# The first chunks of a graph layer: halves of 4 KB rows, loads in the order of use, smaller batches of the layer norm

## The chip, the cores and the metric

The kernel runs on one core of one Trainium2 chip. The metric is device time in microseconds of one execution; a run's time is the median of its executions. The kernel before takes 748.63 us (three executions, 748.61 to 749.05). Times inside an execution come from a hardware profile of one execution and count from the start of its span. "MB" is a million bytes throughout.

## What is computed

A graph layer on 8192 nodes with 128 features, all in float32:

```
def _layernorm(x, axis=-1, eps=1e-05):
    m = jnp.mean(x, axis=axis, keepdims=True)
    v = jnp.var(x, axis=axis, keepdims=True)
    return (x - m) / jnp.sqrt(v + eps)
...
    h = jnp.maximum(_layernorm(x, axis=-1), 0.0)
    neigh = adj @ h
    x = x + h @ W_self.T + neigh @ W_neigh.T + b
```

`adj` is a dense 8192 x 8192 matrix (268 MB), `x` is 8192 x 128 (4.2 MB), and the two weights are 128 x 128. Nearly all the arithmetic is `adj @ h`.

## The kernel before, in words

The product `adj @ h` is done in 256 chunks. A chunk is a block of `adj` of 128 x 2048 floats (1.05 MB), laid out on the host so that each partition reads one row of 8 KB. To keep float32 precision, each operand is split in two parts that TensorE takes at full rate: ScalarE (ACT) copies the chunk to `a_hi` (line 215), VectorE (DVE) subtracts to get `a_lo` (line 307), and TensorE (PE) makes three products of four 128x512 matmuls each: `h_hi` by `a_hi` (line 420), `h_lo` by `a_hi` (423) and `h_hi` by `a_lo` (429). The text calls these hi(c), lo(c) and the three groups of chunk c. Twelve matmuls make a chunk.

`h` comes from `x` in tiles of 128 nodes. For each tile DVE takes statistics and folds them (`gather`, lines 318 and 322). For each batch of tiles DVE adds epsilon (328), ACT takes a root (`root`, 220), and DVE inverts it with a Newton step, six small instructions (`invert`, 335 to 345). For each group of four tiles ACT writes the normalised `h` (223) and its high part `h_hi` (236; `normalise`), and DVE the low part `h_lo` (351). In the first half of the program (chunks 0 to 127) chunk c uses tile c // 2, so a new tile is due every two chunks and a new group every eight.

Each engine works through its own list in order. The tables `BATCHES`, `GATHER` and `X_AT` say behind which chunk a batch is loaded, a tile gathered, a root taken. SyncE (SP) issues the loads in the order in which they are written: a batch of `x`, chunk 0 in four pieces of 128x512 (rows of 2 KB), a batch of `x`, then the chunks with further batches of `x` between them. There are five buffers `raw`, three `a_hi` and two `a_lo`: the load of chunk c waits for lo(c-5), hi(c) for PE to finish chunk c-3, and lo(c) for PE to finish chunk c-2. ACT issues the loads of the weights and the bias at the start. PE first runs matmuls on zeros (lines 469 and 471) while the first data is on its way.

## Time and profile before

| | |
|---|---|
| median of three executions | 748.63 us |
| the profiled execution, its own time | 748.97 us |
| its span | 747.2 us |
| PE busy | 737.3 us (99%) |
| DVE busy | 652.9 us (87%) |
| ACT busy | 564.5 us (76%) |
| read from memory | 277 MB, 376 GB/s over the span |

PE's busy time is modelled from pipelined instructions and hides short waits, so the starts of its instructions say more than its share. The mean of the granted TensorE clock is 0.997 of full speed. The span can be read as two parts: a start of some 50 us, in which the engines wait for one another, and a steady rest.

### The profile page before, as it was taken

The numbers are of one execution on the slowest core, as the hardware profiler recorded it, in microseconds if no ns is written. First come the engines' busy times: TensorE is split into PE (matmuls) and PEld (weight loads), VectorE is DVE, ScalarE is ACT, GpSimd is POOL, SyncE is SP. The second block draws the span as 40 slices with busy tenths as digits, with TensorE's granted clock in tenths as the row PEclk, the third lists the DMA queues.
The fourth block names the chain that finished last, engine by engine and source line by source line (L and its number), as shares of the span: only waits on it lengthen the run. The fifth ranks groups of instructions, "written<-read, shape, count | busy, mean of one in ns | idle before, by whom it ended". The sixth has DMA issues, their size and how long they took to land.

```text
span 747.2 us, 8435 instructions
## 1 busy us (share of the span) xinstructions
PE 737.3 (99%) x3260; PEld 606.8 (81%) x3260; DVE 652.9 (87%) x517; ACT 564.5 (76%) x448; POOL 9.0 (1%) x21
## 2 busy tenths in 40 slices
PE   7999999999999999999999999999999999999998
PEld 5678888888888888888888888888888888888886
DVE  5899999999999999988988888888888888888875
ACT  5877788878777888877877677777777777777773
POOL 0000000000000000000000000000000000000000
PEclk9999999999999999999999999999999999999999
DMA  8999999999999999999999999999999999999990
GB/s 330 403 378 407 393 383 418 375 420 378 411 407 380 423 365 410 379 393 385 403 380 393 371 370 394 394 363 375 386 376 386 380 369 381 373 394 358 379 379 37
DMA packets 42855, 281.69 MB, mean 377 GB/s; under 512 B 4992, under 2 KB 5504, under 8 KB 10176
## 3 DMA queue, kind: packets, MB, share of 16 engines
q1 hardware_dynamic: 41184, 277.10, 94.9%
q0 software_dynamic: 1200, 3.93, 1.3%
q8 instruction: 25, 0.41, 0.2%
q10 hardware_dynamic: 432, 0.13, 0.1%
q14 instruction: 14, 0.11, 0.0%
HBM read 276.96 MB, written 4.19 MB: 376 GB/s over the span
## 4 chain that ended last, share of the span: by engine, by line
PE 94%; DVE 2%; DMA 1%; ACT 1%; SPq 1%; issue 0%; DVEq 0%; ACTq 0%
PE bank L429 30%; PE bank L420 30%; PE bank L423 30%; DVE a_lo L307 2%; DMA raw<-adj_in 1%; PE bank L440 1%; ACT a_hi L215 1%; PE bank L463 0%; PE bank L447 0%; PE bank L461 0%; PE bank L445 0%; PE bank L462 0%; PE bank L446 0%; SPq L157 0%; SPq L173 0%; ACT h L223 0%
## 5 line engine op out<-in xcount | busy, mean ns | idle before, releaser
L307 DVE TENSOR_TENSOR a_lo<-raw,a_hi 128x2048 fp32r<-128x2048 f32 x255 | 582.1, 2289 | 77.6 <-PE bank L429 67.2
L215 ACT CAST a_hi<-raw 128x2048 fp32r<-128x2048 f32 x255 | 487.0, 1915 | 163.1 <-PE bank L429 149.0
L420 PE MATMUL bank<-a_hi,h_hi 128*128 128x512 f32 x1020 | 274.8, 391 | 2.8 <-ACT a_hi L215 2.8
L429 PE MATMUL bank<-a_lo,h_hi 128*128 128x512 f32 x1024 | 275.2, 391 | 1.1 <-DVE a_lo L307 0.9
L423 PE MATMUL bank<-a_hi,h_lo 128*128 128x512 f32 x1020 | 273.7, 390 | 0.0
L429 PEld LDWEIGHTS bank<-a_lo,h_hi 128*128 128x128 f32 x1024 | 192.3, 188 | 43.4 <-DVE a_lo L307 3.4
L423 PEld LDWEIGHTS bank<-a_hi,h_lo 128*128 128x128 f32 x1020 | 192.1, 188 | 40.2
L420 PEld LDWEIGHTS bank<-a_hi,h_hi 128*128 128x128 f32 x1020 | 190.1, 188 | 42.1 <-issue 2.4
L223 ACT ACTIVATE h<-base,shift,rstd 128x128 f32<-128x128 f32 x128 | 52.8, 483 | 2.6 <-DVE shift L345 2.6
L318 DVE BATCH_NORM_STATS2 moments<-base 128x6 f32<-128x128 f32 x64 | 17.8, 286 | 2.3 <-DMA base<-x_in 2.3
L198 POOL DMA_DIRECT2D out<-strip_sb x15 | 8.3, 551 | 709.8 <-DVE strip_sb L367 709.8
L351 DVE TENSOR_TENSOR h_lo<-h,h_hi 128x512 fp32r<-128x512 f32 (+2 forms) x17 | 11.1, 652 | 1.9 <-ACT h L223 1.9
L322 DVE BATCH_NORM_AGGREGATE mean_var<-moments 128x2 f32<-128x6 f32 x64 | 11.0, 179 | 2.0
L367 DVE SCALAR_TENSOR_TENSOR strip_sb<-bank,bias_col,strip_sb 128x512 f32<-128x512 f32 x15 | 11.2, 744 | 0.0
L361 DVE TENSOR_TENSOR ht_lo<-bank,ht_hi 128x512 fp32r<-128x512 f32 x16 | 11.0, 684 | 0.0
L356 DVE TENSOR_TENSOR n_lo<-bank,n_hi 128x512 fp32r<-128x512 f32 x15 | 10.3, 684 | 0.0
L236 ACT CAST h_hi<-h 128x512 fp32r<-128x512 f32 x15 | 9.3, 621 | 0.5
L440 PEld LDWEIGHTS bank<-identity,h 128*128 128x128 f32 x64 | 7.9, 139 | 2.1
L440 PE MATMUL bank<-identity,h 128*128 128x128 f32 x64 | 9.6, 272 | 0.0
L257 ACT CAST ht_hi<-bank 128x512 fp32r<-128x512 f32 x16 | 9.4, 585 | 0.0
L251 ACT CAST n_hi<-bank 128x512 fp32r<-128x512 f32 x15 | 8.7, 579 | 0.0
L469 PE MATMUL bank<-a_lo 128*128 128x512 f32 x14 | 5.2, 546 | 1.5 <-DVE a_lo L298 1.5
(51 smaller groups left out, 90.8 us busy)
## 6 DMA issues: line engine op xcount, KB each, us to landing
raw<-adj_in SPq DMA_DIRECT2D x255, 1024.0 KB, 7.1
strip_sb<-x_t_in SPq DMA_DIRECT2D x16, 256.0 KB, 7.2
out<-strip_sb POOLq DMA_DIRECT2D x15, 256.0 KB, 6.8
base<-x_in SPq DMA_DIRECT2D x7, 512.0 KB, 8.5
raw<-adj_in SPq DMA_DIRECT2D x4, 256.0 KB, 6.4
base<-x_in SPq DMA_DIRECT2D x2, 256.0 KB, 5.0
out<-strip_sb SPq DMA_DIRECT2D x2, 128.0 KB, 1.8
w<-w_t_in ACTq DMA_DIRECT2D x2, 64.0 KB, 3.8
```

Of the source, the lines that this page charges most:

```text
L215: nc.scalar.copy(a_hi[:, c % HI, :], raw[:, c % RAW, :]).then_inc(hi_ready, 1)
L223: return nc.scalar.activation(place, base[:, t, :], ACT.Relu, bias=shift[:, t:t + 1], scale=rstd[:, t:t + 1])
L307: nc.vector.tensor_tensor(a_lo[:, c % LO, :], raw[:, c % RAW, :], a_hi[:, c % HI, :].bitcast(F32), ALU.subtract).then_inc(lo_ready, 1)
L318: stats = nc.vector.bn_stats(moments[:, t, :], base[:, t, :])
L322: stats = nc.vector.bn_aggr(mean_var[:, t, :], moments[:, t, :])
L351: nc.vector.tensor_tensor(h_lo[:, a:b, :], h[:, stage, first:first + b - a, :], h_hi[:, a:b, :].bitcast(F32), ALU.subtract).then_inc(h_lo_ ...
L361: nc.vector.tensor_tensor(ht_lo[:], work[:], ht_hi[:].bitcast(F32), ALU.subtract).then_inc(ht_lo_ready, 1)
L367: nc.vector.scalar_tensor_tensor(out=slot, in0=work[:], scalar=bias_col[:], in1=slot, op0=ALU.add, op1=ALU.add).then_inc(out_ready, 1)
L420: nc.tensor.matmul(bank[:], h_hi[:, tile, :], a_hi[:, c % HI, n * BANK:(n + 1) * BANK], start=first, stop=False)
L423: nc.tensor.matmul(bank[:], h_lo[:, tile, :], a_hi[:, c % HI, n * BANK:(n + 1) * BANK], start=False, stop=False)
L429: mm = nc.tensor.matmul(bank[:], h_hi[:, tile, :], a_lo[:, c % LO, n * BANK:(n + 1) * BANK], start=False, stop=last)
L440: mm = nc.tensor.transpose(work[:, t * P:(t + 1) * P], h[:, q % STAGES, t, :], identity[:])
```

## The change

SP's list at the start changes. Chunks 0 and 1 are each loaded in two halves (128x1024, rows of 4 KB) in place of chunk 0 in four pieces and chunk 1 whole. Batches of `x` come later and are smaller: `BATCHES` has four batches of four tiles, then batches of eight (before: two of four, then eight), and each stands ahead of the chunk named in `X_AT`. The loads of the weights and the bias go from the head of ACT's list to SP's list behind chunk 60, and their split from chunks 40 and 41 to 80 and 81.

Ahead of the change, SP's list at the start of the program (names are destination and source):

```order
L157 DMA base<-x_in 128x512
L173 DMA raw<-adj_in 128x512 x4
L157 DMA base<-x_in 128x512
L163 DMA raw<-adj_in 128x2048
L157 DMA base<-x_in 128x1024
L163 DMA raw<-adj_in 128x2048 x4
L157 DMA base<-x_in 128x1024
```

After it, the same place:

```order
L161 DMA base<-x_in 128x512
L177 DMA raw<-adj_in 128x1024 x4
L161 DMA base<-x_in 128x512
L167 DMA raw<-adj_in 128x2048 x3
L161 DMA base<-x_in 128x512
L167 DMA raw<-adj_in 128x2048 x4
L161 DMA base<-x_in 128x512
```

The batch of eight tiles that stood ahead of chunk 2 is gone from there; four tiles of it stand behind chunk 4, the others behind chunk 8.

`gather`, `add_eps` and `invert` follow the new tables. DVE's list from lo(3) on, before (the rows with `moments`, `mean_var` are a gather, from `guess` to `shift` an invert):

```order
L307 TENSOR_TENSOR a_lo<-raw,a_hi 128x2048
L318 BN_STATS moments<-base 128x6 x2
L322 BN_AGGR mean_var<-moments 128x2 x2
L307 TENSOR_TENSOR a_lo<-raw,a_hi 128x2048
L318 BN_STATS moments<-base 128x6
L322 BN_AGGR mean_var<-moments 128x2
L335 RECIPROCAL guess<-std 128x4
L337 TENSOR_TENSOR scratch<-var_eps,guess 128x4
L339 TENSOR_TENSOR scratch<-scratch,guess 128x4
L341 TENSOR_SCALAR scratch<-scratch 128x4
L343 TENSOR_TENSOR rstd<-guess,scratch 128x4
L345 SCALAR_TENSOR_TENSOR shift<-mean_var,rstd 128x4
```

After, again from lo(3) on:

```order
L309 TENSOR_TENSOR a_lo<-raw,a_hi 128x2048
L323 BN_STATS moments<-base 128x6
L327 BN_AGGR mean_var<-moments 128x2
L333 TENSOR_SCALAR var_eps<-mean_var 128x4
L309 TENSOR_TENSOR a_lo<-raw,a_hi 128x2048
L340 RECIPROCAL guess<-std 128x4
L342 TENSOR_TENSOR scratch<-var_eps,guess 128x4
L344 TENSOR_TENSOR scratch<-scratch,guess 128x4
L346 TENSOR_SCALAR scratch<-scratch 128x4
L348 TENSOR_TENSOR rstd<-guess,scratch 128x4
L350 SCALAR_TENSOR_TENSOR shift<-mean_var,rstd 128x4
L309 TENSOR_TENSOR a_lo<-raw,a_hi 128x2048
```

Behind lo(3) one tile is gathered where there were two, none behind lo(4) where there was one; the invert stays behind lo(4), ahead of lo(5).

On ACT the root of the second batch and the normalising of the second group (`h`, `h_hi`) stand among the high parts as follows, from hi(3) on; before:

```order
L215 CAST a_hi<-raw 128x2048 x3
L220 ACTIVATE std<-var_eps 128x4
L215 CAST a_hi<-raw 128x2048
L223 ACTIVATE h<-base,shift,rstd 128x128 x4
L236 CAST h_hi<-h 128x512
L215 CAST a_hi<-raw 128x2048 x6
```

(the first row is hi(2) to hi(4)) and after, where the first row is hi(3) and hi(4):

```order
L218 CAST a_hi<-raw 128x2048 x2
L223 ACTIVATE std<-var_eps 128x4
L218 CAST a_hi<-raw 128x2048 x2
L226 ACTIVATE h<-base,shift,rstd 128x128 x4
L239 CAST h_hi<-h 128x512
L218 CAST a_hi<-raw 128x2048 x4
```

The normalising moves from behind hi(5) to behind hi(6). The first group is normalised as one tile, one tile and two tiles (before: one and three). PE takes chunk 0 in two halves, each with its three products, and chunk 1 by halves of its first product; its work on zeros is 13 matmuls of 512 columns in place of 14 of 512 and 10 of 256. The core of the diff:

```diff
-BATCHES = [(0, 4), (4, 8)] + [(a, a + 8) for a in range(8, TILES, 8)]
-GATHER = {1: (4, 6), 2: (6, 8), 3: (8, 10)}
+BATCHES = [(0, 4), (4, 8), (8, 12), (12, 16)] + [(a, a + 8) for a in range(16, TILES, 8)]
+GATHER = {1: (4, 5), 2: (5, 7), 3: (7, 8), 5: (8, 9), 6: (9, 10), 8: (10, 11), 9: (11, 12),
+          11: (12, 13), 12: (13, 14), 14: (14, 15), 15: (15, 16)}
+GATHER.update({17 + 3 * (n // 2) + n % 2: (16 + n, 17 + n) for n in range(8)})
...
-X_AT = {1: 2} | {max(4, 2 * BATCHES[i][0] - 27): i for i in range(3, len(BATCHES))}
+X_AT = {2: 1, 5: 2, 9: 3, 13: 4} | {2 * BATCHES[i][0] - 21: i for i in range(5, len(BATCHES))}
+CONSTS_AT = 60
+HALVED = 2
...
             load_x(0)
-            for n in range(PIECES):
-                piece = slice(n * BANK, (n + 1) * BANK)
-                sp.dma_start(raw[:, 0, piece], adj[0, :, piece]).then_inc(piece_loaded[n], 16)
-            load_x(1)
-            for c in range(1, CHUNKS):
-                load_chunk(c)
+            for n in range(2 * HALVED):
+                half = slice(n % 2 * CHUNK // 2, (n % 2 + 1) * CHUNK // 2)
+                sp.dma_start(raw[:, n // 2, half], adj[n // 2, :, half]).then_inc(half_loaded[n], 16)
+            for c in range(HALVED, CHUNKS):
                 if c in X_AT:
                     load_x(X_AT[c])
+                load_chunk(c)
+                if c == CONSTS_AT:
+                    sp.dma_start(w[:, 0, :], w_t[0:D, :]).then_inc(consts_loaded, 16)
...
             root(0)
-            split_piece(0)
-            split_piece(1)
+            split_half(0)
             act.wait_ge(norm_ready, 1)
             normal(h_hi[:, 0, :], 0).then_inc(h_hi_ready, 1)
             normal(h[:, 0, 0, :], 0).then_inc(h_ready, 1)
-            split_piece(2)
-            split_piece(3)
-            split_hi(1)
-            for t in range(1, PER):
+            split_half(1)
+            split_half(2)
+            normal(h_hi[:, 1, :], 1).then_inc(h_hi_ready, 1)
+            normal(h[:, 0, 1, :], 1).then_inc(h_ready, 1)
+            split_half(3)
+            split_hi(2)
+            for t in range(2, PER):
...
-                    if c == GATHERED[i] + 2:
+                    if c == GATHERED[i] + 1:
                         root(i)
-                if c < FIRST and c % 8 == 5 and c // 8 + 1 < GROUPS:
+                if c < FIRST and c % 8 == 6 and c // 8 + 1 < GROUPS:
                     normalise(c // 8 + 1)
...
-                    if c == GATHERED[i] + 2:
+                    if c == GATHERED[i] + 1:
                         invert(i)
-                if c < FIRST and c % 8 == 6 and c // 8 + 1 < GROUPS:
+                if c < FIRST and c % 8 == 7 and c // 8 + 1 < GROUPS:
                     g = c // 8 + 1
```

## Rows read from the trace of the kernel before

**Rows 1.** Timeline, steady part: start us, us, engine, line, operation, tiles, count, [idle before].

```profile
46.10 1.07 PE L429 MATMUL bank<-a_lo,h_hi 128*128 128x512 f32 x4
...
48.82 1.07 PE L429 MATMUL bank<-a_lo,h_hi 128*128 128x512 f32 x4
...
51.74 1.19 PE L429 MATMUL bank<-a_lo,h_hi 128*128 128x512 f32 x4
...
52.77 1.08 PE L420 MATMUL bank<-a_hi,h_hi 128*128 128x512 f32 x4
```

**Rows 2.** Chain of waits up to 56 us: start us, us, what.

```profile
5.23 11.16 DMA raw<-adj_in
...
16.42 1.91 ACT a_hi L215
...
18.35 2.29 DVE a_lo L307
...
28.09 1.66 ACT h L223 x4
...
32.22 2.29 DVE a_lo L307
...
37.77 1.21 PE bank L429 x4
```

**Rows 3.** Timeline: ACT takes chunk 1, then chunk 5.

```profile
12.65 1.90 ACT L215 CAST a_hi<-raw 128x2048 fp32r<-128x2048 f32 x1 [2.38 <-DMA raw<-adj_in]
...
23.89 1.92 ACT L215 CAST a_hi<-raw 128x2048 fp32r<-128x2048 f32 x1 [0.47 <-DMA raw<-adj_in]
```

**Rows 4.** Busy time by stretch; the last number is GB/s of all DMA.

```profile
2.00:8.00 6.00, 5.86 (x24) 4.68 (x22) 3.12 (x16) 2.27 (x4) 0.00 (x0) 1.00 0.91 263
8.00:12.00 4.00, 2.92 (x10) 1.87 (x11) 2.10 (x4) 2.27 (x5) 0.00 (x0) 1.00 1.03 428
```

**Rows 5.** DMA of 22 to 23 us: packets by size.

```profile
DMA packets 102, 0.43 MB, mean 430 GB/s; under 512 B 10, under 2 KB 10, under 8 KB 89
```

**Rows 6.** Timeline of DVE's small work, and two low parts back to back.

```profile
34.85 0.66 DVE L351 TENSOR_TENSOR h_lo<-h,h_hi 128x512 fp32r<-128x512 f32 x1
...
35.43 2.29 DVE L307 TENSOR_TENSOR a_lo<-raw,a_hi 128x2048 fp32r<-128x2048 f32 x1
...
40.24 0.29 DVE L318 BATCH_NORM_STATS2 moments<-base 128x6 f32<-128x128 f32 x1
...
40.66 2.27 DVE L307 TENSOR_TENSOR a_lo<-raw,a_hi 128x2048 fp32r<-128x2048 f32 x1
...
43.47 4.49 DVE L307 TENSOR_TENSOR a_lo<-raw,a_hi 128x2048 fp32r<-128x2048 f32 x2
...
48.30 0.17 DVE L335 RECIPROCAL guess<-std 128x8 f32<-128x8 f32 x1
...
49.40 4.49 DVE L307 TENSOR_TENSOR a_lo<-raw,a_hi 128x2048 fp32r<-128x2048 f32 x2
```

**Rows 7.** Timeline: ACT normalises the second group; the low part that waits for it.

```profile
28.09 1.66 ACT L223 ACTIVATE h<-base,shift,rstd 128x128 f32<-128x128 f32 x4 [2.28 <-DVE shift L345]
...
29.77 0.62 ACT L236 CAST h_hi<-h 128x512 fp32r<-128x512 f32 x1
...
32.22 2.29 DVE L307 TENSOR_TENSOR a_lo<-raw,a_hi 128x2048 fp32r<-128x2048 f32 x1 [1.54 <-ACT a_hi L215]
```

**Rows 8.** Timeline: PE at the start.

```profile
8.91 0.73 PE L477 MATMUL bank<-a_hi,h_hi 128*128 128x512 f32 x2 [1.04 <-ACT h_hi L223]
...
14.70 1.38 PE L420 MATMUL bank<-a_hi,h_hi 128*128 128x512 f32 x4 [2.03 <-ACT a_hi L215]
...
15.88 1.91 PE L423 MATMUL bank<-a_hi,h_lo 128*128 128x512 f32 x4
...
17.59 1.69 PE L429 MATMUL bank<-a_lo,h_hi 128*128 128x512 f32 x4
```

**Rows 9.** Busy time of one stretch; the granted clock is third from the end.

```profile
15.50:18.50 3.00, 3.00 (x9) 2.33 (x8) 2.64 (x7) 2.64 (x3) 0.00 (x0) 0.50 1.01 423
```

More of the change, by code:

```diff
@@ L37 @@
 SLOTS = 3
-PIECES = 4
 HALF = BANK // 2
@@ L474, in _ @@
             pe.wait_ge(h_hi_ready, 1)
[L475 to L481 removed]
+            for half in ((0, 1), (2, 3)):
+                pe.wait_ge(hi_ready, half[0] // 2 + 1)
+                for n in half:
+                    nc.tensor.matmul(psum[n][:], h_hi[:, 0, :], a_hi[:, 0, n * BANK:(n + 1) * BANK],
+                                     start=True, stop=False)
+                pe.wait_ge(h_lo_ready, 1)
+                for n in half:
+                    nc.tensor.matmul(psum[n][:], h_lo[:, 0, :], a_hi[:, 0, n * BANK:(n + 1) * BANK],
+                                     start=False, stop=False)
+                pe.wait_ge(lo_ready, half[0] // 2 + 1)
+                for n in half:
+                    mm = nc.tensor.matmul(psum[n][:], h_hi[:, 0, :], a_lo[:, 0, n * BANK:(n + 1) * BANK],
+                                          start=False, stop=False)
@@ new lines, in _ @@
+            mm.then_inc(chunk_used, 1)
+            pe.wait_ge(hi_ready, 3)
+            for n in range(4):
+                if n == 2:
+                    pe.wait_ge(hi_ready, 4)
+                nc.tensor.matmul(psum[4 + n][:], h_hi[:, 0, :], a_hi[:, 1, n * BANK:(n + 1) * BANK],
+                                 start=True, stop=False)
+            for n in range(4):
+                nc.tensor.matmul(psum[4 + n][:], h_lo[:, 0, :], a_hi[:, 1, n * BANK:(n + 1) * BANK],
+                                 start=False, stop=False)
@@ L483, in _ @@
+            low(1, [(0, psum[4 + n], True, False) for n in range(4)])
             pe.wait_ge(identity_ready, 1)
-            for c in range(1, CHUNKS):
+            for c in range(HALVED, CHUNKS):
                 if c < FIRST:
                     t, e = ORDER[c]
-                    if e == 0 and t == 1:
-                        pe.wait_ge(h_hi_ready, 2)
-                        pe.wait_ge(h_lo_ready, 2)
+                    if e == 0 and t in (1, 2):
+                        pe.wait_ge(h_hi_ready, t + 1)
+                        pe.wait_ge(h_lo_ready, t + 1)
```

98 lines of the change are left out of this document (45 added, 53 removed).

## The prediction

> **What bounds the kernel now.** I read the page first and then asked where PE's regular beat begins. PE is busy for 99% of the span, but that time is modelled, so I went by the starts of its instructions. In the steady part the third product of a chunk starts 2.72 us behind that of the chunk before where nothing waits (46.10 to 48.82 us), and 2.92 us where a low part comes late (51.74 us, chunk 12) [rows 1]. That is the last such delay: from 55 us to the last chunk the view of waits has none for PE. So the rest of the program is a fixed length of PE work, and the change can only move the moment at which PE enters its beat. Chunk 13 begins at 52.77 us [rows 1]. With a beat of 2.72 us that is as if PE had started chunk 0 at 52.77 - 13 x 2.72 = 17.4 us and never waited. Its first real product starts at 8.91 us [rows 8], so the start of the program costs 8.5 us of waiting.
>
> The chain of waits tells who causes it [rows 2]. Up to 16.42 us it is the load of chunk 2; then ACT makes hi(2), and at 18.35 us DVE begins lo(2). From there the chain runs over DVE's list, with one excursion at 28.09 us: DVE's inverse is late for ACT, ACT normalises the second group ahead of hi(6), and DVE waits for hi(6) until 32.22 us. At 37.77 us the chain joins PE, which then has one more short wait, for lo(12) at 51.74 us. lo(12) starts at 49.40 us and takes 2.29 us [rows 6], so it ends at 51.69 us. The bound at the start is thus, in this order, the loads until chunk 2, then DVE from lo(2) to lo(12), which is 51.69 - 18.35 = 33.34 us.
>
> **The change part by part.**
>
> *Loads.* Before chunk 2 can land, less must be read. Up to and with chunk 1 the kernel before reads two batches of `x` (0.26 MB each), two chunks (1.05 MB each) and the weights (0.13 MB), 2.75 MB, and ACT takes chunk 1 at 12.65 us. From chunk 1 (12.65 us) to chunk 5 (23.89 us) [rows 3] come four chunks and the batch of eight tiles, 4.72 MB in 11.24 us, so 0.42 MB per us. After the change chunk 2 is complete with 3.67 MB: the batch of eight (0.52 MB) no longer stands ahead of it and the weights are gone. That is 0.92 MB more than before had at 12.65 us, and at 0.42 MB per us chunk 2 lands at 12.65 + 2.18 = 14.83 us, if the first 2.75 MB move no faster than now. This is the upper bound. From 2 to 8 us, where the loads of 2 KB rows and the weights run, DMA moves 263 GB/s; from 8 to 12 us, with 4 KB and 8 KB rows, 428 [rows 4]. The shortfall is 0.165 x 6 = 0.99 MB, or 2.3 us at 0.42. If the halves lose none of it, chunk 2 lands at 14.83 - 2.3 = 12.5 us, the lower bound. A transfer of just this shape, 128 rows of 4 KB, makes 89 - 10 of the 102 packets between 22 and 23 us, and the rate there is 430 GB/s [rows 5]; but that stream is long under way, and the slow stretch holds the very first transfers too, which stay. I take the middle, 13.7 us. ACT then needs 18.35 - 16.42 = 1.93 us [rows 2] until lo(2) can begin: 15.6 us in place of 18.35, a gain of 2.7 us (1.6 to 3.9).
>
> By the Trainium skill, DMA: Bandwidth & Descriptors, section Bandwidth, transfers should be batched to 1 MiB or more, and its table falls from 341 GB/s at 1 MB to 138 at 64 KB. That speaks against loading chunk 1 in halves, and by it the halves would gain little, which gives the upper bound above; the rate of rows 5 disagrees with it for 0.5 MB in a full queue. No row shows it for the first transfers of a program.
>
> PE's work on chunks 0 and 1 is 24 matmuls of 2.72 / 12 = 0.227 us, 5.4 us. Started no earlier than now, at 8.91 us [rows 8], it ends at 14.4 us, ahead of 15.6. In the new list the first tile's `h_hi` stands behind one half's split (about 1.0 us, half of the 1.9 of a chunk [rows 3]) and not behind two landings, so the start is more likely earlier. This part is hidden under the load of chunk 2 and costed at nothing; the cover is about 1 us.
>
> *DVE from lo(2) to lo(12).* The ten low parts between stay. Two of them back to back take 4.49 us, that is 2.2 us each behind the other [rows 6]. A gathered tile costs 40.66 - 40.24 = 0.42 us [rows 6]. In this stretch the old tables gather 11 tiles (two each behind lo(2) and lo(3), one each behind lo(4) to lo(9) and lo(11)), the new ones 8 (two behind lo(2), one each behind lo(3), lo(5), lo(6), lo(8), lo(9), lo(11)): 3 x 0.42 = 1.26 us less. Both have two inverts and one full `h_lo`. The low part of tiles 2 and 3 moves into the stretch: a group of four costs 35.43 - 34.85 = 0.58 us [rows 6], two tiles some 0.35 us. The wait of 1.54 us for hi(6) [rows 7] goes, since hi(6) now stands ahead of the normalising. What is late next is hi(7): ACT gets chunk 6 four chunks and a batch (4.46 MB, 10.6 us) behind chunk 2, at 24.3 us, ends hi(6) at 26.2, normalises until 28.5 (from 28.09 to 29.77 + 0.62 is 2.3 us [rows 7]) and ends hi(7) at 30.4, when DVE has been free for about 0.3 us. Sum: 33.34 - 1.26 + 0.35 - 1.54 + 0.3 = 31.2 us. lo(12) ends at 15.6 + 31.2 = 46.8 us, 4.9 us earlier than before.
>
> *DVE from lo(12) to lo(17).* Before, nothing waits here. The new tables put more in: tiles gathered behind lo(12), lo(14) and lo(15) (1.26 us), the third group's `h_lo` (0.58), and the extra invert that the batch of four needs (49.40 - 48.30 = 1.10 us, [rows 6]), all ahead of lo(17). With five low parts that is 11.0 + 2.9 = 14.0 us. ACT normalises the third group between hi(14) and hi(15), 2.3 us, for which DVE stands some 0.4 us, as at lo(7). PE's beat for five chunks is 13.6 us. So DVE falls back by 14.4 - 13.6 = 0.8, of which 0.1 us is slack at lo(12): 0.7 us lost. From lo(17) on a chunk with a tile costs DVE 2.62 us and one without 2.2, under the 2.72 us of PE, and inverts come every sixteen chunks again; I cost the rest at nothing, covered by the 0.1 to 0.5 us that DVE gains per chunk.
>
> *The rest.* The later loads of `x` stand six chunks further down SP's list than before, ahead of the load of a chunk c that goes out when lo(c-5) is done; the gather that waits for them stands behind lo(c+2), seven chunks or 19 us later. Weights and bias behind chunk 60 are 0.13 MB, 0.3 us of DMA; a chunk takes 1.05 / 0.42 = 2.5 us of the beat of 2.72, so two chunks make that up, and they are needed at chunk 80. Both at nothing; uncovered, the first would cost DVE the lateness of a batch, the second 0.3 us. The work on zeros ends about 1.5 us earlier, which is wanted, since PE's first product can come earlier.
>
> Sum: 4.9 - 0.7 = 4.2 us. Against the profiled execution's own 748.97 us (its span of 747.2 and 1.8 us around it) that is 744.8; it lies 0.34 us above the median of 748.63, so the median comes to 744.4 us.
>
> **The rivals.**
>
> *The halves bring nothing beyond the missing bytes.* Chunk 2 lands at 14.8 us, the gain falls by 1.1 to 3.1 us, and the time is 745.5. For it: the first transfers of a program are slow whatever their shape. Against it: the rate of the 4 KB rows [rows 5]. The Trainium skill's rule on batching, cited above, would give this time too.
>
> *The head runs at the full rate.* Chunk 2 lands at 12.5 us, gain 5.4, time 743.2. For it: 430 GB/s with rows of 4 KB [rows 5], and the weights no longer share that stretch. Against it: the stretch from 2 us on holds the first batch of `x` too, whose rows of 2 KB stay.
>
> *DVE becomes the bound through the smaller batches.* Over chunks 12 to 32 DVE has 20 low parts (44 us), 13 tiles (5.5), two inverts (2.2) and three `h_lo` (1.7), 53.4 of 54.4 us of PE's beat. If each of the three normalisings in there makes DVE wait 0.4 us, and each low part takes its full 2.29 us and not 2.2, that is 1.2 + 1.8 = 3.0 us against 1.0 of slack: 1.3 us more than the 0.7 counted, and the time 745.7. To bring the gain under 1.5 us it would take more than twice that; 747 to 749 then.
>
> *Slower: PE's clock.* Before, PE stands still for 2.03 us ahead of 14.70 us, and shortly after it has begun again the granted clock is 0.50, the lower of its two levels (1.2 GHz), from 15.5 to 18.5 us [rows 8, 9]; a group of four then takes 17.59 - 15.88 = 1.71 us, a chunk 5.13. By the Trainium skill, TensorE: Matmul & The Clock Gate, section on the clock gate, the throttled state is the default and activity releases it. The new program gives PE less work on zeros, and again gaps in its first chunks. One such spell costs nothing here: chunk 2 may end 2 to 3 us late before DVE, which needs its buffer for lo(4), notices. It decides if the clock stays low from a first product at 8.9 us, as now [rows 8], until T: PE is then at chunk (T - 8.9) / 5.13, and its beat starts from T - 2.72 (T - 8.9) / 5.13. That is over 17.4 us, and the kernel slower, from T = 27 us on; at 33 us it is 20.2, 2.8 us more than before, 751.4.
>
> **How the numbers follow.** My forecast, with chunk 2 landing between 13.0 and 14.4 us, holds 0.53; the halves that bring nothing 0.20 and the full rate 0.13; DVE as the bound 0.10, of which 0.06 with a gain under 1.5 us; the clock 0.04. A measurement of this kernel tells some 0.2% (1.5 us) from no change. So faster 0.90, the same 0.06, slower 0.04. The range goes from a little under the full rate to a little above the DVE case, 742.8 to 746.4 us.
>
> **What would show it.** Right: ACT takes chunk 2 near 13.7 us and DVE begins lo(2) 1.9 us later; lo(12) ends 31 us after that; no wait of 1.5 us for hi(6); chunk 13 starts on PE near 47.8 us and chunk 18 near 62.1 us, from where 2.72 us per chunk. Wrong: DMA again near 260 GB/s from 2 to 8 us; PE waiting for low parts behind chunk 18; a low granted clock behind 20 us; waits of DVE for a batch of `x`.

## The result and the profile after

The changed kernel takes 746.29 us, the median of eight executions (745.48 to 747.71), beside 748.57 us for the kernel before in the same runs. The ratio is 0.9972, with a 95% interval of 0.9961 to 0.9982: by the medians it is faster by 2.28 us (2.1 us by the ratio), about half of the 4.2 us that were forecast, and the time lies near the upper end of the range. The profiled execution took 746.38 us; its span is 744.6 us.

To say where the time went, the two programs are measured against PE's own beat. The third product of a chunk starts 1.81 us into its chunk in the steady part, and a chunk takes 2.72 us, so the **lateness** of chunk c is the start of its third product less 2.72 c less 1.81. It is the moment at which PE would have begun had it never waited, and every wait of PE raises it. Before, at chunk 12, it is 51.74 - 32.64 - 1.81 = 17.29 us [rows 1].

| lateness, us | chunk 2 | chunk 5 | chunk 8 | chunk 12 | chunk 15 | chunk 16 | chunk 17 | chunk 18 and later |
|---|---|---|---|---|---|---|---|---|
| before | 13.72 | 14.91 | 17.09 | 17.29 | 17.43 | 17.43 | 17.43 | 17.43 |
| after | 11.42 | 12.56 | 12.72 | 13.27 | 13.39 | 14.09 | 14.66 | 14.84 |

At chunk 12 the change is 4.0 us ahead. At chunk 18 it is 2.59 us ahead, and this stays to the end of the program: the profiled execution is 748.97 - 746.38 = 2.59 us shorter. So 4.0 us of the 4.9 us forecast at lo(12) had arrived, and 1.4 us of them went between chunk 14 and chunk 18.

The first lines of the page of after; PE's busy time went from 737.3 to 735.9 us, the other engines' stayed:

```profile
span 744.6 us, 8423 instructions
...
PE 735.9 (99%) x3249; PEld 604.1 (81%) x3249; DVE 653.0 (88%) x524; ACT 564.4 (76%) x449; POOL 9.0 (1%) x21
```

The timeline of after, with the columns of [rows 1], from three engines; it answers to [rows 1, 3, 6, 7 and 8]:

```profile
7.82 0.73 PE L484 MATMUL bank<-a_hi,h_hi 128*128 128x512 f32 x2 [0.96 <-ACT h_hi L226]
...
14.39 1.90 ACT L218 CAST a_hi<-raw 128x2048 fp32r<-128x2048 f32 x1 [1.63 <-DMA raw<-adj_in]
...
16.32 2.29 DVE L309 TENSOR_TENSOR a_lo<-raw,a_hi 128x2048 fp32r<-128x2048 f32 x1 [1.89 <-ACT a_hi L218]
...
16.43 1.15 PE L428 MATMUL bank<-a_hi,h_hi 128*128 128x512 f32 x4 [1.04 <-ACT a_hi L218]
...
44.86 1.20 PE L437 MATMUL bank<-a_lo,h_hi 128*128 128x512 f32 x4 [0.20 <-DVE a_lo L309]
...
45.14 2.27 DVE L309 TENSOR_TENSOR a_lo<-raw,a_hi 128x2048 fp32r<-128x2048 f32 x1
...
45.20 1.92 ACT L218 CAST a_hi<-raw 128x2048 fp32r<-128x2048 f32 x1 [1.84 <-DMA raw<-adj_in]
...
47.69 1.92 ACT L218 CAST a_hi<-raw 128x2048 fp32r<-128x2048 f32 x1 [0.57 <-DMA raw<-adj_in]
...
47.72 1.07 PE L437 MATMUL bank<-a_lo,h_hi 128*128 128x512 f32 x4
...
49.51 1.65 ACT L226 ACTIVATE h<-base,shift,rstd 128x128 f32<-128x128 f32 x4
...
53.65 2.29 DVE L309 TENSOR_TENSOR a_lo<-raw,a_hi 128x2048 fp32r<-128x2048 f32 x1 [1.00 <-ACT a_hi L218]
...
62.71 1.21 PE L437 MATMUL bank<-a_lo,h_hi 128*128 128x512 f32 x4 [0.28 <-DVE a_lo L309]
...
63.76 1.09 PE L428 MATMUL bank<-a_hi,h_hi 128*128 128x512 f32 x4
```

PE's first product comes 1.1 us earlier than in [rows 8]. ACT takes chunk 2 at 14.39 us, where before it took it at 16.42 us, and PE waits 1.04 us for it. lo(2) starts at 16.32 us and lo(12) at 45.14 us. Then come the lines that matter: ACT stands idle for 1.84 us before chunk 13 (at 45.20 us) and for 0.57 us before chunk 14 (47.69 us), both times for the load (before, it waited for PE there, see the part on DVE from lo(12) to lo(17) below); it normalises the third group behind hi(14), from 49.51 us on, and DVE waits 1.00 us for hi(15), until 53.65 us. Third products come late after that, chunk 17's by a last 0.28 us, and chunk 18 starts on PE at 63.76 us.

Busy time by stretch, after; the columns are PE, PEld, DVE, ACT and POOL, then granted clock, DMA's share and GB/s. The first two answer to [rows 4], the third to [rows 9]:

```profile
2.00:8.00 6.00, 5.04 (x14) 3.65 (x13) 3.18 (x16) 1.89 (x5) 0.00 (x0) 1.00 0.95 287
8.00:12.00 4.00, 3.84 (x14) 2.14 (x14) 2.73 (x4) 3.22 (x6) 0.00 (x0) 1.00 1.04 372
15.50:18.50 3.00, 2.06 (x8) 1.42 (x8) 2.18 (x1) 2.97 (x5) 0.00 (x0) 1.00 1.00 419
8.00:50.00 42.00, 39.49 (x163) 29.55 (x164) 37.80 (x55) 32.51 (x31) 0.00 (x0) 1.00 1.02 416
40.00:50.00 10.00, 9.80 (x44) 7.76 (x43) 9.76 (x15) 7.51 (x6) 0.00 (x0) 1.00 1.02 422
```

From 2 to 8 us DMA moves 287 GB/s in place of 263, and from 8 to 12 us less than before, 372 in place of 428. The granted clock is 1.00 where it was 0.50. From 8 to 50 us DMA's share is 1.02, and between 40 and 50 us, where ACT takes chunks 12 to 14, it is still full.

The chain of waits of after, in its three parts (start us, us, what), answers to [rows 2]:

```profile
2.12 7.84 DMA raw<-adj_in
...
14.04 10.96 DMA raw<-adj_in
25.02 1.91 ACT a_hi L218
26.94 1.56 ACT h L226 x4
...
51.71 1.91 ACT a_hi L218
53.65 2.29 DVE a_lo L309
...
60.36 2.31 DVE a_lo L309
62.71 1.21 PE bank L437 x4
```

The load path reaches further down than before: a load holds the chain until chunk 6 is taken at 25.02 us, and then ACT with the second group. From 30.99 to 44.86 us it runs over DVE's list, ACT holds it again at 51.71 us with hi(15), and it joins PE for good at 62.71 us, with the third product of chunk 17. Behind 70 us PE waits for nothing until its last tile, as before.

### The profile page after: what moved, and what is told of

It is laid out like the page before. It is cut to its first block, busy times and chain, and to the rows that moved or that the text cites. A ratio compares the mean times of both kernels' runs of the same rounds, so it can differ in the third digit from the quotient of the medians.

```text
span 744.6 us, 8423 instructions
## 1 busy us (share of the span) xinstructions
PE 735.9 (99%) x3249; PEld 604.1 (81%) x3249; DVE 653.0 (88%) x524; ACT 564.4 (76%) x449; POOL 9.0 (1%) x21
## 4 chain that ended last, share of the span: by engine, by line
PE 92%; DVE 3%; DMA 3%; ACT 1%; issue 0%; SPq 0%; DVEq 0%; ACTq 0%
PE bank L437 30%; PE bank L428 29%; PE bank L431 29%; DMA raw<-adj_in 3%; DVE a_lo L309 2%; PE bank L448 1%; ACT a_hi L218 1%; PE bank L470 0%; PE bank L454 0%; PE bank L471 0%; PE bank L469 0%; PE bank L455 0%; PE bank L453 0%; ACT a_hi L212 0%; ACT h L226 0%
## 5 line engine op out<-in xcount | busy, mean ns | idle before, releaser
L223 ACT ACTIVATE std<-var_eps 128x8 f32<-128x8 f32 (+1 forms) x10 | 2.1, 208 | 13.4 <-DVE var_eps L333 13.4
```

## The experiments

Four sets ran, on a chip each, every set beside the kernel before. A time is a median of five or more executions; the ratio is to the kernel before on the same chip, with its 95% interval. Two sets also held the changed kernel itself, since the effects looked for are under a microsecond and one profile is of one execution. Lateness is worked out as above, from each kernel's profiled execution. The kernels are named, in the order in which they come: rows_2k (1), halves_contig, contig_again and head_contig (2), consts_first, c1_whole and x_early (3), short_warm (4), norm2_early and x4_late (5), gather_early (6), contig_norm2 and best (7).

| kernel | time, us | ratio | ACT takes chunk 2, us | lateness at chunk 12 | at chunk 18 |
|---|---|---|---|---|---|
| the change, first runs | 746.29 | 0.9972 (0.9961 to 0.9982) | 14.39 | 13.27 | 14.84 |
| the change again (set 2) | 745.75 | 0.9964 (0.9952 to 0.9976) | 13.84 | 12.73 | 13.87 |
| the change again (set 4) | 746.23 | 0.9966 (0.9954 to 0.9979) | 13.76 | 12.62 | 14.29 |

The two repeats:

> The changed kernel itself, on one chip with the three kernels beside it. Lateness of a chunk is the start of its third product on PE less 2.72 us per chunk and 1.81 us; the profile of the change shows 11.4 at chunk 2, 13.3 at chunk 12, 14.8 at chunk 18 (before: 17.4). Expected: the same within 0.5 us, time near 746.4.

> The changed kernel, beside the other three on one chip. Expected: chunk 2 taken at 13.8 to 14.5 us, lateness 13.9 to 14.9 at chunk 18, time 745.7 to 746.5.

ACT takes chunk 2 at 13.8 us in both, 0.6 us earlier than in the first profile, and from chunk 12 to chunk 18 1.1 and 1.7 us are lost. The loss behind chunk 12 thus belongs to the kernel. Chunk 2 differs between executions: four kernels below (norm2_early, x4_late, gather_early, short_warm) have the same loads up to it, and over these seven profiles ACT takes it between 13.76 and 14.54 us, 14.15 us in the mean.

**1. The length of the rows.** Each half in two transfers of 2 KB rows:

```diff
-                sp.dma_start(raw[:, n // 2, half], adj[n // 2, :, half]).then_inc(half_loaded[n], 16)
+                for m in range(2):
+                    part = slice(n % 2 * CHUNK // 2 + m * BANK, n % 2 * CHUNK // 2 + (m + 1) * BANK)
+                    sp.dma_start(raw[:, n // 2, part], adj[n // 2, :, part]).then_inc(half_loaded[n], 16)
```

> Base is the changed kernel (746.3 us; ACT takes chunk 2 at 14.4 us in its profile). Only the row length is undone: each half of chunks 0 and 1 comes as two loads with rows of 2 KB; order, bytes and all other work stay. Theory A (the row length is what sped up the first loads): DMA from 2 to 8 us falls from 287 towards the 263 GB/s of before, chunk 2 is taken about 0.5 to 1 us later (15 us or more), time about 0.5 to 1 us longer, near 747. Theory B (the first loads are slow whatever their rows; only the bytes ahead of chunk 2 count): chunk 2 within 0.3 us of 14.4, time within 0.5 us of 746.3.

746.99 us, ratio 0.9974 (0.9964 to 0.9985), chunk 2 at 14.72 us. The same stretch as above, in this kernel:

```profile
2.00:8.00 6.00, 4.29 (x13) 3.05 (x11) 2.42 (x15) 1.18 (x3) 0.00 (x0) 1.00 0.82 232
```

The first rows are slower, 232 GB/s, and chunk 2 comes 0.33 us later than in the first profile of the change and 0.9 us later than in its repeats. The ratio cannot be told from that of the first runs; beside the repeats, on other chips, it is some 0.7 us worse by the ratio. No run of the change stood on this chip, so the two theories cannot be decided between. The length of the rows was worth up to a microsecond, not the 2.3 us that the best case of the prediction gave to it and the weights.

**2. Where the halves lie in memory.** The halves of chunks 0 and 1 come from an array of their own, in which each half is one contiguous block; in `adj` a half row of 4 KB is followed by 4 KB of the other half. Only the host's layout of the input differs, and with it the array from which the halves come.

```diff
-                sp.dma_start(raw[:, n // 2, half], adj[n // 2, :, half]).then_inc(half_loaded[n], 16)
+                sp.dma_start(raw[:, n // 2, half], head[n, :, :]).then_inc(half_loaded[n], 16)
```

> Base is the changed kernel. The four halves of chunks 0 and 1 are laid out by the host one behind the other, so that each is 0.52 MB in one piece with rows of 4 KB, where now each row of 4 KB is read at a pitch of 8 KB. Theory A (the pitch of the half rows slows the first loads): DMA from 2 to 8 us rises from 287 towards 400 GB/s, chunk 2 is taken 1 to 1.5 us earlier (near 13 us), time about 1 us shorter, if the loads of chunks 13 to 15 don't take it back. Theory B (the first loads of a program are slow whatever their place): 280 to 300 GB/s, chunk 2 at 14.2 to 14.6 us, time within 0.5 us of 746.3.

745.37 us, ratio 0.9949 (0.9937 to 0.9962); chunk 2 at 13.32 us. It ran once more in set 4, beside the change on one chip:

> The changed kernel with the four halves contiguous, as in the run of that kernel before, now beside the changed kernel on one chip. Theory A (the pitch of 8 KB slows them): chunk 2 0.5 to 1.1 us earlier than the changed kernel's in this set, time 0.6 to 1.3 us shorter. Theory B (the difference of the first set was one of chips or executions): both within 0.4 us.

745.19 us, ratio 0.9952 (0.9938 to 0.9966). Here are the two kernels of set 4. The change, timeline of ACT and DVE:

```profile
13.76 1.90 ACT L218 CAST a_hi<-raw 128x2048 fp32r<-128x2048 f32 x1 [2.07 <-DMA raw<-adj_in]
...
53.13 2.29 DVE L309 TENSOR_TENSOR a_lo<-raw,a_hi 128x2048 fp32r<-128x2048 f32 x1 [1.13 <-ACT a_hi L218]
```

and by stretch:

```profile
2.00:8.00 6.00, 4.87 (x15) 3.22 (x13) 3.78 (x17) 2.44 (x6) 0.00 (x0) 1.00 0.93 315
8.00:12.00 4.00, 3.36 (x13) 2.36 (x14) 3.00 (x5) 3.48 (x5) 0.00 (x0) 1.00 1.01 376
```

With contiguous halves, timeline:

```profile
13.20 1.90 ACT L218 CAST a_hi<-raw 128x2048 fp32r<-128x2048 f32 x1 [1.63 <-DMA raw<-adj_in]
...
52.76 2.29 DVE L309 TENSOR_TENSOR a_lo<-raw,a_hi 128x2048 fp32r<-128x2048 f32 x1 [1.30 <-ACT a_hi L218]
```

and by stretch:

```profile
2.00:8.00 6.00, 5.30 (x16) 3.57 (x14) 3.76 (x17) 2.52 (x6) 0.00 (x0) 1.00 0.94 336
8.00:12.00 4.00, 3.46 (x14) 2.37 (x15) 3.05 (x4) 3.34 (x5) 0.00 (x0) 1.00 1.01 405
```

Chunk 2 comes 0.56 us earlier, the DMA rate is higher in both stretches, and the medians differ by 1.0 us (746.23 and 745.19), with ranges that do not meet (745.97 to 747.05, and 744.97 to 745.85); the two profiled executions differ by 0.54 us (745.97 and 745.43). Over all profiles the two do not overlap: chunk 2 comes between 12.89 and 13.62 us in the five profiles with contiguous halves, and between 13.76 and 14.54 us in the seven named above. So this layout is faster, by some 0.9 us at chunk 2. That the gap between the half rows is what costs is not shown: the halves also come from another array, and with chunk 1 read in whole rows, without a gap (c1_whole, below), chunk 2 comes no earlier than in the change. If it is the gap, it is that in chunk 0.

The first two batches of `x`, too, from contiguous blocks (their rows of 2 KB then lie side by side) bring nothing more that can be measured:

```diff
-                sp.dma_start(base[:, a:b, :], x[:, a:b, :]).then_inc(x_loaded[i], 16)
+                source = x_head[i, :, :, :] if i < 2 else x[:, a:b, :]
+                sp.dma_start(base[:, a:b, :], source).then_inc(x_loaded[i], 16)
```

> The changed kernel with all loads ahead of chunk 2 contiguous in memory: the four halves, and the first two batches of x, whose rows of 2 KB lie 32 KB apart now. Theory A (the pitch of rows slows the first loads): chunk 2 is taken 0.3 us or more earlier than with contiguous halves alone, at 12.5 us or before, 2 to 8 us at 350 GB/s or more. Theory B (the first loads are slow whatever their place in memory, and differ between executions): chunk 2 at 12.9 to 13.8 us, as with the halves alone, time within 0.4 us of that kernel's.

745.27 us, ratio 0.9952 (0.9940 to 0.9965); chunk 2 at 13.02 us.

**3. Bytes, weights and the halves of chunk 1.** Three kernels change what stands in the queue ahead of chunk 2. The weights and the bias back at the head of ACT's list, as before the change:

```diff
+            act.dma_start(w[:, 0, :], w_t[0:D, :]).then_inc(consts_loaded, 16)
+            act.dma_start(w[:, 1, :], w_t[D:2 * D, :]).then_inc(consts_loaded, 16)
+            act.dma_start(bias_col[:], bias).then_inc(consts_loaded, 16)
```

> Base is the changed kernel. Weights and bias are again loaded from the head of ACT's list, as before the change; all else stays. Theory A (their 0.13 MB and small rows cost the first loads): chunk 2 is taken 0.3 to 0.8 us later than 14.4, time 0.3 to 0.8 us longer. Theory B (they only fill gaps): chunk 2 within 0.2 us, time within 0.4 us of 746.3.

746.45 us, ratio 0.9966 (0.9953 to 0.9978), chunk 2 at 14.24 us: no difference from the change. Moving them to chunk 60 brought nothing that can be measured.

Chunk 1 in one transfer, both of its halves waiting for it:

```diff
-            for n in range(2 * HALVED):
+            for n in range(2):
...
+            sp.dma_start(raw[:, 1, :], adj[1, :, :]).then_inc(half_loaded[2], 16)
```

> The changed kernel with chunk 1 loaded whole, in rows of 8 KB that lie one behind the other; ACT still takes it in two halves, both of which wait for the whole. Theory A (the pitch of the half rows slows the first loads, halves of chunk 1 among them): DMA from 2 to 8 us rises, chunk 2 is taken 0.3 to 0.7 us earlier than 14.4 us, time 0.3 to 0.7 us shorter than the changed kernel's. Theory B (only chunk 0 and the very first transfers are slow): chunk 2 within 0.2 us of 14.4, time within 0.3 us, though chunk 1 on PE ends up to 1 us later, hidden under the load of chunk 2.

745.76 us, ratio 0.9961 (0.9948 to 0.9973), beside 745.75 us for the change on the same chip. Chunk 2 is taken at 13.94 us, beside 13.84. Reading chunk 1 whole, which also takes the gap out of its rows, neither gains nor loses. The Trainium skill, DMA: Bandwidth & Descriptors, section Bandwidth, has a table, taken with loads issued from GpSimd, that falls from 341 GB/s at 1 MB to 138 at 64 KB. By it one transfer of 1 MB should do better than two of half that size; this pair, issued from SyncE, shows neither better nor worse.

Two batches of four tiles (0.52 MB) ahead of chunk 2:

```diff
-X_AT = {2: 1, 5: 2, 9: 3, 13: 4} | {2 * BATCHES[i][0] - 21: i for i in range(5, len(BATCHES))}
+X_AT = {2: 1, 13: 4} | {2 * BATCHES[i][0] - 21: i for i in range(5, len(BATCHES))}
...
+                if c == 2:
+                    load_x(2)
+                    load_x(3)
```

> The changed kernel with the third and fourth batch of x (0.52 MB together) loaded ahead of chunk 2, where the kernel before had its batch of eight; all else stays. Theory A (the bytes ahead of chunk 2 set the start of DVE's chain): chunk 2 is taken 0.52 / 0.42 = 1.25 us later, at 15.6 us, lateness at chunk 12 1.25 us more (14.5), and since the loads of chunks 5 to 15 then have nothing ahead of them but chunks, ACT's waits there get no longer; time 0.6 to 1.2 us longer than the changed kernel's. Theory B (the queue is full until chunk 15, so only the bytes up to chunk 15 count, and those are the same): lateness at chunk 18 and time within 0.3 us of the changed kernel's.

747.01 us (eleven executions, 746.05 to 748.90), ratio 0.9979 (0.9970 to 0.9987): 1.26 us more than the change on the same chip. By the prediction's rate the bytes are 0.52 / 0.42 = 1.25 us. That the two agree so closely is in part luck: in the profiled execution chunk 2 comes 2.09 us later than in the change's on this chip, and chunk 18 1.82 us later (lateness 15.69 and 13.87). So the bytes ahead of chunk 2 are worth 1.3 to 2 us, of the 3.1 us that lie between the change and the kernel before on this chip; no run takes the rest apart. The profiled execution, of 748.54 us, shows something besides. PE in its timeline:

```profile
17.97 2.05 PE L431 MATMUL bank<-a_hi,h_hi 128*128 128x512 f32 x4 [2.90 <-ACT a_hi L221]
...
21.52 1.91 PE L440 MATMUL bank<-a_lo,h_hi 128*128 128x512 f32 x4
```

and a stretch of it:

```profile
18.00:20.00 2.00, 2.00 (x5) 1.63 (x6) 2.00 (x1) 1.97 (x4) 0.00 (x0) 0.50 1.03 434
```

Chunk 2 is taken at 15.93 us, PE stands still for 2.90 us, and then the granted clock is 0.50, the lower of its two levels. Between chunk 2 and chunk 3 the lateness rises from 14.27 to 15.42 us, and it stays there until chunk 16. But none of this is left at the end. lo(17) on DVE, and the third product of chunk 17, which starts when it is done (61.26 + 2.29 = 63.55 us):

```profile
61.26 2.29 DVE L312 TENSOR_TENSOR a_lo<-raw,a_hi 128x2048 fp32r<-128x2048 f32 x1
...
63.61 1.20 PE L440 MATMUL bank<-a_lo,h_hi 128*128 128x512 f32 x4
```

DVE waited for nothing of PE's on the way: from the start of lo(2) to that of lo(17) it took 43.40 us here and 43.67 in the change on this chip. So PE would have waited for lo(17) without the spell too, and the spell cost nothing at the end.

This execution loses more behind chunk 18: the lateness goes from 15.69 to 16.59 us at chunks 31 to 33 and to 16.99 by chunk 89. At the first place it is again ACT's normalising behind a chunk that came late, here chunk 30, for which DVE waits at lo(31):

```profile
99.77 2.29 DVE L312 TENSOR_TENSOR a_lo<-raw,a_hi 128x2048 fp32r<-128x2048 f32 x1 [1.71 <-ACT a_hi L221]
```

**4. The work on zeros.** One matmul on zeros in place of 13:

```diff
-            for n in range(13):
+            for n in range(1):
```

> The changed kernel with one matmul on zeros at the start of PE in place of 13, so that its clock is still on its lower level at the first products. Theory A (a spell at half clock in the first chunks is hidden, since PE waits for chunk 2 there): a chunk takes 5.1 us on PE until the clock rises, chunk 1 ends up to 2 or 3 us later, lateness at chunk 12 and the time within 0.4 us of the changed kernel's. Theory B (PE then enters its beat late): lateness at chunk 18 over 15.5, time 1 us or more longer, up to 2 us more than before if the clock stays low until 33 us.

745.81 us, ratio 0.9964 (0.9951 to 0.9976), chunk 2 at 14.54 us: no loss beside the runs of the change. PE in the timeline:

```profile
7.62 1.22 PE L484 MATMUL bank<-a_hi,h_hi 128*128 128x512 f32 x2 [5.37 <-ACT h_hi L226]
...
15.01 1.07 PE L437 MATMUL bank<-a_lo,h_hi 128*128 128x512 f32 x4
...
16.59 1.16 PE L428 MATMUL bank<-a_hi,h_hi 128*128 128x512 f32 x4 [0.52 <-ACT a_hi L218]
```

Two matmuls take 1.22 us, where they take 0.73 us in the change. All of chunk 0 runs slowly, but PE still waits 0.52 us for chunk 2. Slow matmuls cost nothing while the loads are the bound. The granted clock stands at 1.00 all the while:

```profile
8.00:9.00 1.00, 1.00 (x3) 0.43 (x3) 0.63 (x2) 1.00 (x1) 0.00 (x0) 1.00 1.00 322
```

so the rate of these first matmuls has to be read from their durations. A second run shows the same: in rows_2k PE stands still for 2.25 us before its first product, the first matmuls again take 1.22 us for two, the granted clock is 0.50, and PE still waits 0.91 us for chunk 2.

```profile
9.00:10.00 1.00, 1.00 (x3) 0.44 (x3) 0.58 (x3) 0.94 (x1) 0.00 (x0) 0.50 1.05 393
```

**5. The loss behind chunk 12.** Two kernels take the wait for hi(15) away in different ways. In one, ACT normalises the third group behind hi(12), not behind hi(14):

```diff
-                if c < FIRST and c % 8 == 6 and c // 8 + 1 < GROUPS:
-                    normalise(c // 8 + 1)
+                for g in range(1, GROUPS):
+                    if c == (12 if g == 2 else 8 * g - 2):
+                        normalise(g)
```

> Base is the changed kernel. ACT normalises the third group behind hi(12) and not behind hi(14); DVE's list and all loads stay. Theory A (DVE's wait of 1.00 us for hi(15), the normalising standing between two late loads, is lost to the end): that wait goes to 0.2 us or less, chunk 18 starts on PE 0.6 to 1.0 us earlier than 63.8, time 0.6 to 1.0 us shorter, near 745.5. Theory B (DVE's list, with the extra invert ahead of lo(17), is late anyway, or the load of chunk 15 is): chunk 18 within 0.3 us of 63.8, time within 0.4 us of 746.3.

745.26 us, ratio 0.9950 (0.9938 to 0.9963). DVE behind lo(14) in this kernel; lo(15) follows its gather at once:

```profile
52.12 0.29 DVE L324 BATCH_NORM_STATS2 moments<-base 128x6 f32<-128x128 f32 x1
...
52.54 2.27 DVE L310 TENSOR_TENSOR a_lo<-raw,a_hi 128x2048 fp32r<-128x2048 f32 x1
```

The lateness goes from 13.21 us at chunk 12 to 13.68 us at chunk 18: 0.5 us are lost, not the 1.57, 1.14 and 1.67 us of the three profiles of the change. In the other kernel only a load moves, the batch of eight tiles from ahead of chunk 13 to ahead of chunk 16:

```diff
-X_AT = {2: 1, 5: 2, 9: 3, 13: 4} | {2 * BATCHES[i][0] - 21: i for i in range(5, len(BATCHES))}
+X_AT = {2: 1, 5: 2, 9: 3, 16: 4} | {2 * BATCHES[i][0] - 21: i for i in range(5, len(BATCHES))}
```

> The changed kernel with the batch of eight tiles that stands ahead of chunk 13 (0.52 MB) moved behind chunk 15; its first tile is gathered behind lo(17). Theory A (DVE's wait of 1.0 us for hi(15) comes from the loads: chunks 13 and 14 land late, and ACT's normalising behind hi(14) passes that on): ACT takes chunk 14 up to 1.25 us earlier, or when PE frees its buffer, the wait for hi(15) falls to 0.3 us or less, lateness from chunk 12 to 18 grows by 0.5 to 0.8 and not 1.1 to 1.6, time 0.6 to 0.9 us shorter than the changed kernel's. Theory B (ACT's list alone makes it: 1.9 + 2.3 + 1.9 us for hi(14), the normalising and hi(15) against two beats of 5.4): the wait stays at 0.8 to 1.0 us, time within 0.4 us.

745.26 us, ratio 0.9953 (0.9941 to 0.9966), 0.97 us less than the change on the same chip, though the executions overlap (744.45 to 746.55, and 745.97 to 747.05). ACT takes chunks 13 and 14, and DVE lo(15), as follows:

```profile
44.33 1.91 ACT L218 CAST a_hi<-raw 128x2048 fp32r<-128x2048 f32 x1 [0.57 <-DMA raw<-adj_in]
...
46.81 1.92 ACT L218 CAST a_hi<-raw 128x2048 fp32r<-128x2048 f32 x1 [0.57 <-DMA raw<-adj_in]
...
52.77 2.29 DVE L309 TENSOR_TENSOR a_lo<-raw,a_hi 128x2048 fp32r<-128x2048 f32 x1 [0.16 <-ACT a_hi L218]
```

ACT's wait before chunk 13 is 0.57 us, where it was 1.84 in the first profile of the change: 1.27 us, the bytes of the batch. Chunk 14 is taken 0.88 us earlier than in the first profile of the change (chunk 2 only 0.21 us earlier), the wait for hi(15) falls from 1.00 to 0.16 us, and from chunk 12 to chunk 18 0.72 us are lost (13.22 to 13.94). ACT's work is unchanged here, so the batch of `x` in front of chunk 13 is one cause of the wait, and ACT's normalising behind the late chunk is the other: either of them moved takes it away. What stays, 0.5 to 0.7 us, is lost with hardly a wait for hi(15). The prediction's 0.7 us had 0.4 us of that wait in it, so that it put DVE's list alone at 0.3 us.

**6. Less work on DVE's list ahead of lo(12).** The second batch's four tiles are all gathered behind lo(1), while DVE waits for chunk 2, and the root and the invert follow behind chunk 3:

```diff
-GATHER = {1: (4, 5), 2: (5, 7), 3: (7, 8), 5: (8, 9), 6: (9, 10), 8: (10, 11), 9: (11, 12),
+GATHER = {1: (4, 8), 5: (8, 9), 6: (9, 10), 8: (10, 11), 9: (11, 12),
...
-                    if c == GATHERED[i] + 1:
+                    if c == max(GATHERED[i] + 1, 3):
```

(the last edit stands twice, for `root` and for `invert`)

> The changed kernel with the four tiles of the second batch gathered behind lo(1), while DVE waits for chunk 2 anyway (1.89 us before lo(2) in the profile of the change), and its root and inverse behind chunk 3; three tiles, 1.26 us, leave DVE's list behind lo(2) and lo(3). Theory A (from lo(2) on DVE's list is the only bound until chunk 18): lateness 1.0 to 1.3 us less than the changed kernel's at chunks 5 to 12, and as much less at chunk 18, time 1.0 us shorter. Theory B (hi(15) is bound by the landing of chunk 14 and by ACT's normalising behind it, not by DVE): lateness 0.8 to 1.3 us less at chunks 5 to 12, but DVE's wait for hi(15) grows from 1.0 to 2 us or more, and at chunk 18 and in the time less than 0.4 us is left of it.

746.03 us, ratio 0.9961 (0.9948 to 0.9973). DVE's list between lo(2) and lo(12) is shorter by three gathers, 1.26 us, yet the lateness still rises by 1.86 us from chunk 2 to chunk 12 (11.00 to 12.86), as in the change (1.85). DVE waits instead:

```profile
18.94 2.29 DVE L309 TENSOR_TENSOR a_lo<-raw,a_hi 128x2048 fp32r<-128x2048 f32 x1 [0.41 <-ACT a_hi L218]
...
30.58 2.29 DVE L309 TENSOR_TENSOR a_lo<-raw,a_hi 128x2048 fp32r<-128x2048 f32 x1 [0.83 <-ACT a_hi L218]
```

lo(3) waits for ACT 0.41 us and lo(7) 0.83 us, 1.24 in all. ACT normalises tiles before each of the two, hi(3) and hi(7), and in front of the second stands a wait for the load of chunk 6: ACT and the loads stand right behind DVE in this stretch. Neither theory held: the lateness at chunks 5 to 12 did not fall by a microsecond, and DVE's wait for hi(15) stayed at 1.12 us.

**7. Versions that beat both.** The edits of the contiguous halves (2) and of the normalising behind hi(12) (5) together:

> The changed kernel with both edits that brought something: halves of chunks 0 and 1 contiguous in memory, and the third group normalised behind hi(12). Theory A (the two losses lie one behind the other, the landing of chunk 2 and ACT's list between chunks 14 and 15, and add up): lateness 12.2 at chunk 12 and 12.7 at chunk 18, time 2.1 us under the changed kernel's, near 744.2. Theory B (with the earlier start the loads of chunks 13 to 16, in a queue that is full from the start, become the bound): ACT waits for each of chunks 13 to 16, lateness 13.2 or more at chunk 18, time 745 or more.

744.40 us, ratio 0.9945 (0.9933 to 0.9958), 1.35 us less than the change on the same chip. And this with (6) and the invert of the fourth batch at chunk 19:

```diff
+ROOT_AT = {i: max(c + 1, 3) for i, c in GATHERED.items()} | {3: 19}
...
-                    if c == GATHERED[i] + 1:
+                    if c == ROOT_AT[i]:
```

> The changed kernel with four edits: contiguous halves, the third group normalised behind hi(12), the second batch gathered behind lo(1), and the fourth batch's root and inverse behind chunk 19 and not 16. Theory A (load of chunk 2, DVE's list and ACT's normalising follow one another as bounds, and each edit takes off its share): against the kernel with the first two edits (744.4 us; lateness 9.9 at chunk 2, 11.8 at chunk 12, 12.3 at chunk 18) 1.0 us less at chunk 12 and 1.2 less at chunk 18, time near 743.3. Theory B (the loads of chunks 13 to 18 bound it once PE is that early): ACT waits for each of them, DVE waits for ACT there, lateness at chunk 18 still 12 or more, time within 0.4 us of 744.4.

744.45 us (744.18 to 744.86), ratio 0.9941 (0.9928 to 0.9955). The lateness is 12.50 us at chunk 12 and 12.50 us at chunk 18: nothing is lost between them. 0.4 us come back at chunks 64 and 65 (12.51 to 12.91), where ACT normalises behind hi(62) and DVE waits for hi(63):

```profile
183.12 2.29 DVE L311 TENSOR_TENSOR a_lo<-raw,a_hi 128x2048 fp32r<-128x2048 f32 x1 [1.51 <-ACT a_hi L219]
```

Theory A's 743.3 us were not reached. Chunk 2 came at 13.62 us in this profile and at 12.89 in that of the two edits, so the profiles do not say what the two further edits are worth up to chunk 12. The two kernels cannot be told apart in time; both are some 4.5 us under the kernel before. The executions of the second lie within 0.7 us.

## Why the prediction was half right

**What bounds the kernel.** That only the start can move, and that all of its gain reaches the end, held: the 2.59 us at chunk 18 are the 2.59 us of the profiled executions. The order of the bounds, loads and then DVE, held in part. From lo(2) to lo(14) DVE waits for nothing but 0.04 us at lo(7). But the loads do not fall behind as a bound: DMA's share is 1.02 from 8 to 50 us, ACT waits for the loads of chunks 6, 9, 10, 13 and 14 (0.55 to 1.84 us), and in (6) DVE's list could be shortened without any gain.

**Loads.** The term put chunk 2 at 13.7 us, the middle of its bounds, and a gain of 2.7 us. It was 14.39 us, and lo(2) started at 16.32 us, a gain of 2.03 us. The mean of the seven profiles is 14.15 us, so the term was some 0.4 us too good, and the first profile adds 0.2 us by chance. The arithmetic of bytes was right (ACT takes chunk 6 10.63 us behind chunk 2, 10.6 computed). The step that was off is how much of the shortfall from 2 to 8 us the change wins back: the middle took half of it, 1.1 us, and the shortfall had been set down to the 2 KB rows and the weights. The weights cost nothing that can be measured (3) and the length of the rows up to a microsecond (1); where the halves lie in memory, which the step did not look at, costs some 0.9 us at chunk 2 (2), and even contiguous halves leave 322 to 336 GB/s in that stretch. The row that argued for the halves [rows 5] is of a queue that is long under way, as the prediction itself said. The rival in which the halves bring nothing beyond the missing bytes, with chunk 2 at 14.8 us, was nearer to the first profile than the middle was; the repeats lie nearer the middle.

**PE's first chunks.** Costed at nothing with 1 us of cover; PE waits 1.04 us for chunk 2. Held, and (4) shows that it holds even with chunk 0 at half the rate.

**DVE from lo(2) to lo(12).** 31.2 us were forecast. From 16.32 us to the end of lo(12) at 45.14 + 2.27 = 47.41 us it is 31.1 us, and the wait of [rows 7] is gone. The sum held, and the reason given for it, DVE's own list, is what bounds the profile of after; it is not the only one, since in (6) ACT's list and the loads gave the same length. And PE's entry was already set at chunk 11, whose third product waits 0.20 us for lo(11) behind an invert; so 4.28 us at the end of lo(12) became 4.02 us at PE.

**DVE from lo(12) to lo(17).** This is the term that missed, here and in the repeats. It allowed 14.4 us, of which 0.4 for hi(15), and 0.7 us lost. From 47.41 us to the end of lo(17), at 60.36 + 2.31 = 62.67 us, it is 15.26 us. DVE's wait for hi(15) was 1.00 us in place of 0.4, which is most of it; the five low parts took 2.27 to 2.31 us each, where the term had put 2.2, which is the rest. PE lost 1.57 us between chunks 12 and 18, beside 0.14 in the kernel before. The failing step is the wait of 0.4 us, "as at lo(7)", and behind it "The rest", with its later loads "at nothing". It asked when the tiles of a batch are needed, and not what stands behind the batch in the queue: 0.52 MB ahead of chunk 13 take 1.25 us, the next chunks land late, ACT normalises behind a late hi(14), and DVE gets hi(15) late. x4_late and norm2_early show both halves of this. In the kernel before, ACT waited for PE at chunk 13, not for the load:

```profile
47.27 1.91 ACT L215 CAST a_hi<-raw 128x2048 fp32r<-128x2048 f32 x1 [0.80 <-PE bank L429]
```

Up to chunk 13 both kernels read the same 24 tiles of `x`. The change only puts part of them later, so the same bytes must have landed by chunk 13, and PE wants them 4 us earlier. Two readings in the prediction were off without changing its sum. The old list, too, had two gathers and an `h_lo` between lo(12) and lo(17), so the new tables add only a gather and the invert there. The prediction also says that the loads of `x` go six chunks down the list; the batch in question goes from behind chunk 5 to ahead of chunk 13, seven chunks.

The misses add up: 0.7 us at lo(2), less 0.1 from lo(2) to lo(12), 0.3 for chunk 11, and 0.7 behind lo(12) make 1.6 us, which is 746.38 less the 744.8 that was forecast for a profiled execution.

**The rivals.** DVE as the bound through smaller batches: what this rival named, a wait at the normalising and low parts of 2.29 us, was measured once, at chunks 15 to 17. Behind chunk 18 PE waits for nothing in the profile of after, and with the normalising, the gathers and the invert placed otherwise (7) nothing is lost between chunks 12 and 18; so it is the order there, not the amount of DVE's work. Further down the cover is thin: x_early loses 1.3 us behind chunk 18, halves_contig 0.46, best 0.4 and the change in set 4 0.13, the other profiles nothing. PE's clock: in the profile after its mean is 0.999, and the spell of [rows 9] is gone. Where it fell the sentence "One such spell costs nothing here" held: in rows_2k PE still waited for chunk 2, and in x_early it was late by at least 1.15 us until chunk 16, and then chunk 17 was bound by lo(17) all the same. The Trainium skill, TensorE: Matmul & The Clock Gate, Part 1: The HAM clock gate, has activity release the clock; the traces agree in that the granted clock is 0.50 behind PE's standing still for 2.03 us [rows 8, 9], for 2.25 us (rows_2k) and for 2.90 us (x_early), and 1.00 behind 1.04 us (after). In short_warm the record has 1.00 behind 5.37 us, against the durations of the matmuls.

**What is left open.** Why the first transfers of the program stay under the later 420 GB/s even when contiguous, whether the gap between half rows or the array that they come from costs the 0.9 us at chunk 2, and why chunk 2 of the same kernel comes at 13.8 us in one execution and at 14.4 in another. Each lateness is of one execution, and the executions of one kernel differ by a microsecond and more.

## What to carry to other kernels

When a queue of loads is full, a transfer delays everything behind it by its own bytes; whoever moves one must ask which chunk lands late there, and what the engine that takes this chunk does next. A step that ACT takes between two chunks should stand where the loads are ahead, not behind the chunk that a batch has just delayed. When an experiment takes work from the engine that seems the bound and nothing moves, look for the engine that waits right behind it before taking more.
